# A gated-attention and ternary-FFN kernel: the low-rank products of the first FFN layer moved from 128-row to paired 64-row matmuls, with new orders of work on every engine

## The chip, the cores and the metric

One core of a Trainium2 chip runs the kernel; the metric is the device time of one execution in microseconds (us). The engines are PE (TensorE, matmuls; its weight loads are a row of their own, PEld), DVE (VectorE), ACT (ScalarE), POOL (GpSimd) and SP (SyncE, which here only issues DMAs). Each works through its own list in order, and semaphores tie the lists together.

## What is computed

For a sequence batch `x` of 8 x 1024 x 256, layer-normed to `xn`, the result is `x + attention(xn) + ffn(xn)`. Cut to what matters:

```python
# attention, 16 heads of 16, decayed by a gate, causal
S = cumsum(K V^T * R / Gc, axis=1) * Gc
attention = (Q . S) @ Wo.T
# ffn; tern() rounds each weight to -1, 0 or 1 with a scale for each row
h = xn @ tern(w_fc).T + gate * (xn @ v.T @ fast_b.T @ u.T)      # v has 16 rows: low rank
r = maximum(h, 0)
ffn = (r * r) @ tern(w_proj).T
```

The low-rank term is the one that changes: `z = xn @ v.T` has 16 columns for each token, and it is multiplied with a 16 x 1024 matrix `fast_b.T @ u.T` to be added to the hidden layer of 1024.

## The kernel before

The 8192 tokens are cut into 32 units of 256 (`b` from 0 to 7, `u` from 0 to 3), each of two chunks of 128. The steps of one unit are spread over several rounds: in round (b, u), called a slot, PE finishes the attention of the next unit (`values`, `state_updates`, `carried`), makes the scores of the one after it, the projections `queries_t`, `keys` and `values_gates` of the third one, the first FFN layer of the next (`hidden`), and the second FFN layer and the output projection of the present one (`projected`, `attn_projected`). Each engine has its list written out: a `prologue` (weight preparation, and units 0 to 3 in part), `slot` for 27 rounds, and an `epilogue`. No engine looks ahead in its list; what stands first and waits holds up all behind it.

Most operands are split into two f16 parts, high and low, so that products keep their precision. The low-rank product does so in the rows of one matmul: `rank_w` holds in rows 0 to 47 the high, the high and the low part of the 16 x 1024 matrix, `z_stack` the low, the high and the high part of `z`; all other of the 128 rows are zero. `hidden(b, u, q)` makes quarter q of the hidden layer in bank `hid_a` (q even) or `hid_b` (q odd): for each of two blocks of 128 hidden features, four matmuls with `xt_h` and `xt_l` (L2418) and one with `rank_w` (L2420). So a unit has 8 low-rank matmuls over all 128 rows, each with 256 columns. ACT's `rectified` (L1142) reads the bank, and `hidden` waits until the same bank was read.

`z` reaches `z_stack` by ACT `z_high` (L1099), DVE `z_low` (L1800) and a DMA transpose that SP issues (`turn_z`, L519).

`values` (L2384) and `state_updates` (L2361) use the array in four column strips: four matmuls with 32 columns of weights stand side by side. `rank_products` (L2180) uses 16 rows of it. All other matmuls use 128 x 128.

The start-up: DMAs bring weights and the first units in; ACT takes the scales of the ternary weights (`fc_sums`, L1230; `proj_sums`, L1238); POOL compares the weights with them (`fc_highs` L829, `fc_lows` L821, `proj_highs` L842, `proj_lows` L836), 256 or 1024 elements at a time, and also does `normalise` (L672), `xt_low` (L679), `columns_low` (L849), `split_decay` (L731) and `weigh_values` (L719), whose result `v_pad` the first `values` needs. SP issues `turn_keys` (L558), `stack_queries` (eight DMAs, L492) and `stack_keys` (four, L571) for each unit; scores need both stacks.

## Time and profile before

| | us |
|---|---|
| median of 3 runs | 637.83 (637.13 to 639.09) |
| span of the profiled execution | 637.8 |
| PE busy | 620.1 (97%) |
| PE weight loads busy | 545.8 (86%) |
| DVE busy | 528.7 (83%) |
| ACT busy | 443.3 (70%) |
| POOL busy | 387.3 (61%) |
| L2420, the low-rank matmuls, busy | 34.9 for each of two banks, 128 matmuls each |

The profiled execution's span is the time of the runs within 0.01%, so nothing lies around it that the sum has to add. Matmuls overlap: one takes 0.27 us from its start to its end, but the next starts 0.11 us after it where nothing stands in the way. So what a matmul costs is read from the start of the next, or from the chain of waits, which counts only the time that each piece adds to the end. Times in the rows are us from the span's start.

### The profile page before, as it was taken

How to read it: one execution, taken by the hardware profiler on the slowest of the kernel's cores; microseconds unless marked ns; L12 is line 12 of the kernel's file. 1: busy time of each engine (PE TensorE's matmuls, PEld its weight loads, DVE VectorE, ACT ScalarE, POOL GpSimd, SP SyncE). 2: the span in 40 equal slices, each digit the busy share in tenths (PEclk: the TensorE clock that was granted, in tenths of full speed). 3: DMA queues.
4: the chain of work that ended last, by engine and by line, in shares of the span. 5: the costliest groups of instructions: out<-in, count | busy, mean ns of one | idle time of the engine just before them, and what ended most of it. 6: DMA issues, size and time to landing. Idle time of an engine off the chain costs nothing.

```text
span 637.8 us, 21397 instructions
## 1 busy us (share of the span) xinstructions
PE 620.1 (97%) x7710; PEld 545.8 (86%) x7710; DVE 528.7 (83%) x1241; ACT 443.3 (70%) x1036; POOL 387.3 (61%) x505
## 2 busy tenths in 40 slices
PE   7789999999999999999999999999999999999997
PEld 7667888888888888888888888888888888888886
DVE  7678978899888888898789988798988887897863
ACT  4568766677776667776666767775777766677664
POOL 4896666555656665556566565655565665666454
PEclk7689999999999999999999999999999999999999
DMA  9446656886796887866788887668887477775631
GB/s 303 104 97 107 131 106 147 136 145 131 139 147 109 141 138 130 143 133 128 121 145 132 132 146 145 125 106 136 134 143 151 117 137 131 135 130 124 115 54 51
DMA packets 190361, 83.31 MB, mean 131 GB/s; under 512 B 121888, under 2 KB 189728, under 8 KB 190256
## 3 DMA queue, kind: packets, MB, share of 16 engines
q1 hardware_dynamic: 188016, 79.32, 68.4%
q10 hardware_dynamic: 2240, 2.62, 1.3%
q8 instruction: 62, 1.02, 0.8%
q14 instruction: 43, 0.35, 0.2%
HBM read 12.43 MB, written 8.39 MB: 33 GB/s over the span
## 4 chain that ended last, share of the span: by engine, by line
PE 89%; POOL 4%; issue 2%; DMA 2%; SPq 1%; DVE 1%; ACT 1%; ACTq 0%; DVEq 0%; POOLq 0%
PE y_bank L2447 17%; PE attn_bank L2384 9%; PE hid_b L2418 8%; PE hid_a L2418 8%; PE front_b L2313 7%; PE y_bank L2462 7%; PE front_b L2272 7%; PE front_a L2294 6%; PE attn_bank L2397 4%; PE score_a L2346 4%; PE score_b L2346 4%; PE hid_b L2420 2%; PE hid_a L2420 2%; PE score_b L2361 2%; POOL sq_l L821 1%
## 5 line engine op out<-in xcount | busy, mean ns | idle before, releaser
L1871 DVE TENSOR_TENSOR sq_l<-relu_sq,sq_h 128x512 f16<-128x512 f32 x128 | 115.8, 907 | 3.7 <-ACT relu_sq L1162 2.6
L2447 PE MATMUL y_bank<-wproj_t,sq_h 128*128 128x256 f16 x504 | 117.0, 273 | 0.2 <-DVE sq_l L1871 0.2
L2447 PE MATMUL y_bank<-wproj_t,sq_l 128*128 128x256 f16 x504 | 117.0, 273 | 0.0
L1829 DVE TENSOR_TENSOR masked<-score_a,shapes_sb 128x512 f32<-128x512 f32 x128 | 88.2, 689 | 29.6 <-PE score_a L2346 29.0
L1829 DVE TENSOR_TENSOR masked<-score_b,shapes_sb 128x512 f32<-128x512 f32 x128 | 87.5, 684 | 14.0 <-PE score_b L2346 13.7
L746 POOL TENSOR_TENSOR state_diag<-state,state_mask 128x256 f32<-128x256 f32 x56 | 46.8, 836 | 70.7 <-DVE state L1847 34.3
L1153 ACT ACTIVATE sq_h<-relu_sq 128x512 f16<-128x512 f32 x128 | 79.0, 618 | 0.9
L1162 ACT ACTIVATE relu_sq<-relu_sq 128x512 f32<-128x512 f32 x128 | 78.7, 616 | 0.8 <-DVE sq_l L1871 0.7
L2418 PE MATMUL hid_b<-xt,wfc_t 128*128 128x256 f16 x512 | 73.6, 273 | 0.0
L2418 PE MATMUL hid_a<-xt,wfc_t 128*128 128x256 f16 x512 | 73.4, 273 | 0.1
L672 POOL TENSOR_SCALAR xn<-x_sb,neg_mean,rstd 128x256 f32<-128x256 f32 x64 | 42.3, 662 | 50.1 <-DVE rstd L1723 49.9
L679 POOL TENSOR_TENSOR xn<-xn 128x512 f16<-128x512 f32 x31 | 35.9, 1159 | 58.7 <-ACT xn L985 58.7
L2384 PE MATMUL attn_bank<-masked,v_pad 128*32 128x128 f32 x2048 | 68.4, 274 | 0.6 <-POOL v_pad L719 0.6
L719 POOL TENSOR_TENSOR v_pad<-vg,write 128x256 f32<-128x256 f32 x64 | 38.6, 624 | 42.8 <-DVE write L1818 42.8
L2313 PE MATMUL front_b<-wvg_h,xt 128*128 128x304 f16 x256 | 61.6, 299 | 3.1 <-DVE wvg_l L1561 2.8
L1142 ACT ACTIVATE relu_sq<-hid_b,hid_scale 128x256 f32<-128x256 f32 x128 | 53.6, 473 | 13.4 <-PE hid_b L2420 13.2
L2384 PEld LDWEIGHTS attn_bank<-masked,v_pad 128*32 128x32 f32 x2048 | 52.9, 110 | 7.2 <-issue 6.1
L1047 ACT ACTIVATE vg<-front_b 128x304 f32<-128x304 f32 x64 | 27.5, 430 | 42.1 <-PE front_b L2313 42.1
L1001 ACT ACTIVATE q<-front_b 128x512 f16<-128x512 f32 x32 | 19.1, 596 | 53.3 <-PE front_b L2272 51.8
L766 POOL TENSOR_TENSOR attn_l<-attn,attn_h 128x256 fp32r<-128x256 f32 x64 | 55.8, 874 | 0.2
L1142 ACT ACTIVATE relu_sq<-hid_a,hid_scale 128x256 f32<-128x256 f32 x128 | 52.5, 460 | 4.3 <-PE hid_a L2420 4.3
L2447 PEld LDWEIGHTS y_bank<-wproj_t,sq_h 128*128 128x128 f16 x504 | 49.3, 98 | 6.2 <-DVE sq_l L1871 0.5
(224 smaller groups left out, 1656.9 us busy)
## 6 DMA issues: line engine op xcount, KB each, us to landing
q_diag<-q SPq DMA_DIRECT2D x256, 64.0 KB, 2.8
k_stack<-k SPq DMA_DIRECT2D x128, 128.0 KB, 4.3
x_sb<-in_x SPq DMA_DIRECT2D x32, 256.0 KB, 3.2
out_y<-y_both SPq DMA_DIRECT2D x31, 256.0 KB, 3.2
relu_sq<-in_w_fc ACTq DMA_DIRECT2D x1, 1024.0 KB, 11.5
pj_nat<-in_w_proj ACTq DMA_DIRECT2D x1, 1024.0 KB, 14.2
y_both<-in_w_qk ACTq DMA_DIRECT2D x1, 512.0 KB, 5.1
w_stage<-in_w_qkvz_t SPq DMA_DIRECT2D x1, 512.0 KB, 6.7
```

What stands on the lines that cost most here:

```text
L746: nc.gpsimd.tensor_tensor(state_diag[:].rearrange("p t (g s e) -> p (t g) s e", s=2, e=HD), lanes.unsqueeze(2).to_broadcast([P, KT * 4, 2, ...
L766: nc.gpsimd.tensor_tensor(attn_l[:, u % 2, c], attn[:, c], attn_h[:, u % 2, c].bitcast(F32), ALU.subtract).then_inc(attn_l_done, 1)
L1142: last = nc.scalar.activation(relu[:, n, half], hid_bank[n][:, half], ACT.Relu, scale=hid_scale[:, 2 * q + i:2 * q + i + 1])
L1153: nc.scalar.activation(sq_h[:, q], relu[:, q % 2], ACT.Square).then_inc(sq_h_done, 1)
L1162: nc.scalar.activation(sq[:, n], relu[:, n], ACT.Square).then_inc(sq_done, 1)
L1829: nc.vector.tensor_tensor(masked[:, c, g].rearrange("p (h n) -> p h n", h=4), score_bank[g % 2][:].rearrange("p (h n) -> p h n", h=4), cau ...
L1871: nc.vector.tensor_tensor(sq_l[:, q], sq[:, n], sq_h[:, q], ALU.subtract).then_inc(sq_l_done, 1)
L2313: last = mm(front_b[:, 0:VG], part[:, at, c, t], w[:, t], start=(n == 0), stop=(n == 3 * KT - 1), skip_group_check=True)
L2346: last = mm(score_bank[g % 2][:, i * 2 * P:(i + 1) * 2 * P], k_stack[:, par, g, c, i], q_diag[:, par, 2 * g + i, :, c * P:(c + 1) * P], st ...
L2384: last = mm(attn_bank[32 * q:32 * q + 32, (c * KT + half) * P:(c * KT + half + 1) * P], v_pad[:, par, c, 8 * half + 2 * q + odd], masked[: ...
L2418: mm(place, wfc_t[:, t, j * P:j * P + P], part[:, at, :, t], start=(t == 0 and part is xt_h), stop=False)
L2447: last = mm(out_part(b, u, c), part[:, q, at:at + P], wproj_t[:, 2 * q + i], start=(q == i == n == 0 and (c == 0 or last_of_all(b, u))), s ...
```

## The change

- The low-rank products leave `hidden` for a step of their own, `low_rank_part(b, u, q)` for q = 0 and q = 2. It issues four matmuls of 64 rows: for each i, one on rows 0 to 63 into `hid_a` and one on rows 64 to 127 into `hid_b`. `hidden` then adds its eight matmuls onto what stands there.
- `low_rank_part` waits until both banks were read (`relu_done` up to the quarter before), for `z_turned`, and in the first unit for the weights. `hidden` waits for nothing any more.
- `z16`, `rank_nat` and `rank_w` hold the parts twice, in rows 0 to 47 and 64 to 111: ACT `z_high` writes four blocks of 16 columns in place of two, DVE `z_low` two in place of one, `rank_rows` and `rank_low` have twice as many instructions.
- `state_updates` waits itself for `v_pad` and `k_tok`, `proj_sums` for `write_sums`, and POOL's `xt_low(0, 1)` for unit 0's.
- The lists of all engines are new: slot, prologue and epilogue. SP loads x five units ahead in place of four and turns `z` one slot later, first in its list. In the slot, PE has `hidden(*nxt, 0)` between `values` and `carried`, and both `low_rank_part`s stand apart. In the prologues ACT begins with `fc_sums` and `proj_sums`, DVE has `fc_scales` ahead of `scalars_of(0, 0)` (in the slot it has `write_factors` behind `unit_out` and `stats_of`), and POOL has `fc_highs(0)` ahead of `normalise(0, 0, 0)`.

```diff
--- before.py
+++ after.py
...
             def slot(b, u):
-                nxt, prev, after = unit_after(b, u, 1), unit_after(b, u, -1), unit_after(b, u, 2)
-                load(*unit_after(b, u, 4))
+                nxt, after = unit_after(b, u, 1), unit_after(b, u, 2)
+                turn_z(*nxt)
                 turn_tokens(*unit_after(b, u, 3))
                 stack_keys(*after)
                 turn_decays(*nxt)
-                turn_z(*after)
                 spread_totals(*after)
                 store(*unit_after(b, u, -2))
+                load(*unit_after(b, u, 5))
                 stack_queries(*unit_after(b, u, 3))
                 turn_keys(*unit_after(b, u, 3))
...
             def prologue():
+                load(1, 1)
                 load(0, 3)
+                load(1, 0)
+                turn_tokens(0, 1)
                 turn_keys(0, 0)
                 stack_queries(0, 0)
-                turn_tokens(0, 1)
                 stack_keys(0, 0)
-                load(1, 0)
                 turn_z(0, 0)
...
             def prologue():
+                clear_even_queries(0)
                 clear_first()
-                clear_odd_values()
-                clear_even_queries(0)
                 clear_even_queries(1)
                 clear_rank()
+                fc_highs(0)
                 normalise(0, 0, 0)
                 normalise(0, 0, 1)
                 columns_low(0)
-                columns_low(1)
-                fc_highs(0)
+                fc_lows(0)
                 normalise(0, 1, 0)
                 normalise(0, 1, 1)
+                columns_low(1)
+                normalise(0, 2, 0)
                 xt_low(0, 1)
-                fc_lows(0)
                 fc_highs(1)
+                normalise(0, 2, 1)
                 fc_lows(1)
                 proj_highs(0)
                 proj_highs(1)
                 proj_lows(0)
+                sums_before(0, 0)
                 proj_lows(1)
-                sums_before(0, 0)
-                normalise(0, 2, 0)
-                normalise(0, 2, 1)
                 xt_low(0, 2)
...
-                nc.scalar.activation(z16[:, u % 2, :, RANK:3 * RANK].rearrange("p c (s k) -> p c s k", s=2),
-                                     vg[:, u % 2, :, D:LOGITS].unsqueeze(2).to_broadcast([P, CH, 2, RANK]),
+                nc.scalar.activation(z16[:, u % 2].rearrange("p c (s k) -> p c s k", k=2 * RANK)[:, :, :, 0:RANK],
+                                     vg[:, u % 2, :, D:LOGITS].unsqueeze(2).to_broadcast([P, CH, 4, RANK]),
                                      ACT.Copy).then_inc(z_h_done, 1)
...
             def prologue():
-                rstd_guess(0, 0)
-                causal_taken()
-                ident_taken()
-                columns_high(0)
-                first_high()
-                columns_high(1)
                 fc_sums(0)
                 fc_sums(1)
+                proj_sums()
+                rstd_guess(0, 0)
+                columns_high(0)
                 rstd_guess(0, 1)
+                columns_high(1)
+                first_high()
+                rstd_guess(0, 2)
...
-                rows, cols = slice(2 * RANK, 3 * RANK), slice(512 * i, 512 * i + 512)
                 dve.wait_ge(rank_taken, i + 1)
-                nc.vector.scalar_tensor_tensor(out=rank_w[rows, cols], in0=score_bank[i][rows], scalar=rank_fit[rows],
-                                               in1=rank_w[rows, cols], op0=ALU.mult,
-                                               op1=ALU.subtract).then_inc(rank_low_done, 1)
+                for side in range(2):
+                    rows = slice(64 * side + 2 * RANK, 64 * side + 3 * RANK)
+                    to = rank_w[rows, 512 * i + 256 * side:512 * i + 256 * side + 256]
+                    last = nc.vector.scalar_tensor_tensor(out=to, in0=score_bank[i][rows, 256 * side:256 * side + 256],
+                                                          scalar=rank_fit[rows], in1=to, op0=ALU.mult,
+                                                          op1=ALU.subtract)
+                last.then_inc(rank_low_done, 1)
...
-                nc.vector.tensor_tensor(z16[:, u % 2, :, 0:RANK], vg[:, u % 2, :, D:LOGITS],
-                                        z16[:, u % 2, :, RANK:2 * RANK], ALU.subtract).then_inc(z_l_done, 1)
+                sides = z16[:, u % 2].rearrange("p c (s k) -> p c s k", s=2)
+                nc.vector.tensor_tensor(sides[:, :, :, RANK:2 * RANK],
+                                        vg[:, u % 2, :, D:LOGITS].unsqueeze(2).to_broadcast([P, CH, 2, RANK]),
+                                        sides[:, :, :, 0:RANK], ALU.subtract).then_inc(z_l_done, 1)
...
                 mask(*after, 1, 1)
+                unit_out(*nxt)
+                stats_of(*unit_after(b, u, 5))
                 write_factors(*after)
                 mask(*after, 1, 2)
-                unit_out(*nxt)
...
             def prologue():
+                clear_odd_queries(0)
                 clear_sums()
-                clear_even_values()
-                clear_odd_queries(0)
+                clear_odd_queries(1)
+                row_maxima()
                 stats_of(0, 0)
-                row_maxima()
                 write_switch()
                 waits_for_stats(0, 0)
                 moments_of(0, 0)
+                head_powers()
+                stats_of(0, 1)
+                fc_scales()
+                write_columns()
+                decay_columns()
                 scalars_of(0, 0)
-                head_powers()
-                decay_columns()
-                refine_rstd(0, 0)
-                write_columns()
-                scale_columns(0)
-                gate_maxima()
-                scale_columns(1)
-                stats_of(0, 1)
-                token_maxima()
                 waits_for_stats(0, 1)
                 moments_of(0, 1)
+                scale_columns(0)
+                scale_columns(1)
+                refine_rstd(0, 0)
+                scalars_of(0, 1)
+                stats_of(0, 2)
...
+            def low_rank_part(b, u, q):
+
+                if not exists(b):
+                    return
+                if started(upto(b, u, 4, q) - 1):
+                    pe.wait_ge(relu_done, upto(b, u, 4, q) - 1)
                 pe.wait_ge(z_turned[u % 2], turned_upto(b, u))
                 if first_of_all(b, u):
                     pe.wait_ge(fc_taken_done, 4)
                     pe.wait_ge(rank_low_done, 2)
                 for i in range(2):
+                    for side in range(2):
+                        j, rows = 2 * (q + side) + i, slice(64 * side, 64 * side + 64)
+                        mm(hid_bank[side][:, i * UNIT:(i + 1) * UNIT], rank_w[rows, j * P:j * P + P],
+                           z_stack[rows, u], start=(i == 0), stop=False, skip_group_check=True)
+
+            def hidden(b, u, q):
+
+                if not exists(b):
+                    return
+                at = nth(b, u) % TBUFS
+                bank = hid_bank[q % 2]
+                for i in range(2):
                     j = 2 * q + i
                     place = bank[:, i * UNIT:(i + 1) * UNIT]
                     for t in range(KT):
                         for part in (xt_h, xt_l):
-                            mm(place, wfc_t[:, t, j * P:j * P + P], part[:, at, :, t],
-                               start=(t == 0 and part is xt_h), stop=False)
-                    last = mm(place, rank_w[:, j * P:j * P + P], z_stack[:, u], start=False, stop=True)
+                            last = mm(place, wfc_t[:, t, j * P:j * P + P], part[:, at, :, t],
+                                      start=False, stop=(t == KT - 1 and part is xt_l), skip_group_check=True)
                 last.then_inc(hid_full, 1)
 
             def out_part(b, u, c):
@@ -2466,190 +2487,202 @@
                 last.then_inc(y_full, 1)
...
             def slot(b, u):
-                nxt, prev, after = unit_after(b, u, 1), unit_after(b, u, -1), unit_after(b, u, 2)
+                nxt, after = unit_after(b, u, 1), unit_after(b, u, 2)
                 values(*nxt, 0)
                 state_updates(*nxt)
+                low_rank_part(*nxt, 0)
                 values(*nxt, 1)
+                hidden(*nxt, 0)
                 carried(*nxt, 0)
+                cumulate(*after)
                 queries_t(*unit_after(b, u, 3))
+                carried(*nxt, 1)
                 projected(b, u, 0)
-                carried(*nxt, 1)
-                cumulate(*after)
-                hidden(*nxt, 0)
-                hidden(*nxt, 1)
+                keys(*unit_after(b, u, 3))
                 scores(*after, 0, 0)
                 scores(*after, 0, 1)
                 values_gates(*unit_after(b, u, 3), 0)
-                keys(*unit_after(b, u, 3))
+                projected(b, u, 1)
                 scores(*after, 0, 2)
+                projected(b, u, 2)
                 scores(*after, 0, 3)
+                hidden(*nxt, 1)
+                scores(*after, 1, 0)
+                projected(b, u, 3)
+                scores(*after, 1, 1)
+                values_gates(*unit_after(b, u, 3), 1)
+                low_rank_part(*nxt, 2)
+                scores(*after, 1, 2)
+                scores(*after, 1, 3)
                 hidden(*nxt, 2)
-                scores(*after, 1, 0)
-                projected(b, u, 1)
-                values_gates(*unit_after(b, u, 3), 1)
-                scores(*after, 1, 1)
-                projected(b, u, 2)
-                scores(*after, 1, 2)
-                projected(b, u, 3)
-                scores(*after, 1, 3)
+                hidden(*nxt, 3)
                 attn_projected(b, u)
-                hidden(*nxt, 3)
...
                 values(0, 1, 0)
+                hidden(0, 1, 3)
                 state_updates(0, 1)
+                carried(0, 1, 0)
+                cumulate(0, 2)
                 values(0, 1, 1)
-                carried(0, 1, 0)
-                queries_t(0, 3)
-                cumulate(0, 2)
-                projected(0, 0, 2)
...
             def epilogue():
                 values(7, 3, 0)
+                low_rank_part(7, 3, 0)
+                projected(7, 2, 0)
                 state_updates(7, 3)
+                carried(7, 3, 0)
+                hidden(7, 3, 0)
+                hidden(7, 3, 1)
+                projected(7, 2, 1)
                 values(7, 3, 1)
-                hidden(7, 3, 0)
-                carried(7, 3, 0)
-                hidden(7, 3, 1)
-                projected(7, 2, 0)
-                projected(7, 2, 1)
+                low_rank_part(7, 3, 2)
+                projected(7, 2, 2)
+                projected(7, 2, 3)
+                hidden(7, 3, 2)
                 carried(7, 3, 1)
-                projected(7, 2, 2)
-                hidden(7, 3, 2)
-                projected(7, 2, 3)
                 attn_projected(7, 2)
```

## Rows read from the trace of the kernel before

**Rows 1.** The page's chain of work that ended last: shares of the span by engine.

```profile
PE 89%; POOL 4%; issue 2%; DMA 2%; SPq 1%; DVE 1%; ACT 1%; ACTq 0%; DVEq 0%; POOLq 0%
```

**Rows 2.** Stretches: length, PE, PEld, DVE, ACT, POOL busy, granted clock, DMA share, GB/s.

```profile
20.00:30.00 10.00, 6.63 (x39) 4.94 (x37) 7.29 (x23) 5.47 (x13) 8.62 (x11) 0.66 0.44 103
30.00:40.00 10.00, 7.48 (x68) 5.83 (x67) 6.59 (x20) 5.93 (x13) 10.00 (x9) 0.84 0.61 106
...
90.00:430.00 340.00, 339.29 (x4298) 300.75 (x4297) 293.69 (x675) 243.72 (x569) 205.87 (x274) 1.00 0.76 134
```

**Rows 3.** Chain of waits in one slot: start, us added, what.

```profile
302.67 0.11 PE hid_b L2420
...
303.33 1.01 PE attn_bank L2384 x32
...
304.78 0.87 PE attn_bank L2384 x32
305.65 0.64 PE attn_bank L2397 x4
...
308.48 0.45 PE attn_bank L2397 x4
```

**Rows 4.** PE's order of time at two changes of the array's shape: start, us, what.

```profile
303.05 0.27 PE L2420 MATMUL hid_b<-z_stack,rank_w 128*128 128x256 f16 x1
303.25 0.41 PE L2384 MATMUL attn_bank<-masked,v_pad 128*32 128x128 f32 x6
...
19.84 0.49 PE L2272 MATMUL front_b<-xt,wqk 128*128 128x256 f16 x3
20.26 0.53 PE L2180 MATMUL score_a<-low_rank_sb 16*128 16x48 f32 x3
```

**Rows 5.** Chain of waits in the start-up, after the first column-strip matmuls.

```profile
53.92 0.33 PE score_a L2346 x2
```

**Rows 6.** ACT's order of time in the start-up, with the idle time before and its releaser.

```profile
13.38 0.42 ACT L1230 ACTIVATE sq_h<-relu_sq 128x256 f16<-128x256 f32 x1 [0.74 <-DMA relu_sq<-in_w_fc]
...
16.58 0.19 ACT L973 ACTIVATE log_var<-var_eps 128x2 f32<-128x2 f32 x1
...
27.04 1.05 ACT L1238 ACTIVATE y_both<-pj_nat 128x1024 f16<-128x1024 f32 x1
```

**Rows 7.** POOL's order of time in the start-up.

```profile
9.15 1.10 POOL L672 TENSOR_SCALAR xn<-x_sb,neg_mean,rstd 128x256 f32<-128x256 f32 x2 [4.40 <-DVE rstd L1723]
...
17.37 3.63 POOL L829 TENSOR_SCALAR sq_h<-relu_sq,fc_scale 128x256 f16<-128x256 f32 x4 [3.50 <-DVE fc_inv L1582]
...
23.46 1.16 POOL L679 TENSOR_TENSOR xn<-xn 128x512 f16<-128x512 f32 x1 [1.39 <-ACT xn L985]
...
35.45 5.67 POOL L842 TENSOR_SCALAR y_both<-pj_nat,pj_scale 128x1024 f16<-128x1024 f32 x2
...
50.24 1.22 POOL L719 TENSOR_TENSOR v_pad<-vg,write 128x256 f32<-128x256 f32 x2
...
54.16 1.04 POOL L731 COPY decay_halves<-decay 128x1024 uint16<-128x1024 uint16 x1
```

**Rows 8.** SP's order of time in the start-up: what its queue issues.

```profile
20.14 1.34 SPq L558 DMA_TRANSPOSE k<-k_tok  x1
22.28 5.19 SPq L492 DMA_DIRECT2D q_diag<-q  x8
...
28.87 2.54 SPq L571 DMA_DIRECT2D k_stack<-k  x4
```

**Rows 9.** DMA issues by line: count, KB each, median us from issue to landing.

```profile
k_stack<-k SPq DMA_DIRECT2D x128, 128.0 KB, 4.3
```

**Rows 10.** PE's order of time in the start-up.

```profile
40.38 0.38 PE L2346 MATMUL score_a<-q_diag,k_stack 128*128 128x256 f16 x2
...
51.52 1.08 PE L2384 MATMUL attn_bank<-masked,v_pad 128*32 128x128 f32 x32 [0.59 <-POOL v_pad L719]
```

**Rows 11.** Who waited for whom: us in total, times, longest.

```profile
POOL v_pad L719 <- DVE write L1818: 42.8, 31, 5.2
```

More of the change, by code:

```diff
@@ L793, in slot @@
                 attn_high(*nxt, 0)
[L794 to L795 removed]
+                diagonal_state(*after, 0)
             def clear_first():
@@ L909, in prologue @@
+                normalise(1, 1, 1)
+                diagonal_state(0, 1, 0)
+                attn_low(0, 0, 1)
+                sums_before(0, 2)
+                attn_high(0, 1, 0)
+                attn_high(0, 1, 1)
+                split_decay(0, 2)
+                residual(0, 0)
                 diagonal_state(0, 1, 1)
-                attn_low(0, 0, 0)
-                sums_before(0, 2)
-                attn_low(0, 0, 1)
-                output_low()
                 weigh_values(0, 2, 0)
-                split_decay(0, 2)
+                xt_low(1, 1)
@@ L2556, in prologue @@
+                scores(0, 1, 0, 2)
+                values_gates(0, 2, 1)
+                projected(0, 0, 1)
+                scores(0, 1, 0, 3)
+                scores(0, 1, 1, 0)
+                hidden(0, 1, 0)
+                hidden(0, 1, 1)
+                queries_t(0, 3)
                 scores(0, 1, 1, 1)
-                values_gates(0, 2, 0)
+                low_rank_part(0, 1, 2)
+                projected(0, 0, 2)
+                hidden(0, 1, 2)
                 scores(0, 1, 1, 2)
-                values_gates(0, 2, 1)
@@ L2581, in prologue @@
-                hidden(0, 2, 0)
+                hidden(0, 2, 1)
                 scores(0, 2, 1, 1)
+                projected(0, 1, 0)
+                queries_t(1, 0)
+                projected(0, 1, 1)
                 scores(0, 2, 1, 2)
-                attn_projected(0, 0)
                 scores(0, 2, 1, 3)
-                queries_t(1, 0)
+                projected(0, 1, 2)
                 values(0, 2, 0)
+                cumulate(0, 3)
                 state_updates(0, 2)
+                carried(0, 2, 0)
```

640 lines of the change are left out of this document (318 added, 322 removed).

## The prediction, made blind

> **What bounds the kernel now.** I read the chain of waits first: PE adds 89% of it and no other engine more than 4% [rows 1]. Then the stretches: from 90 to 430 us PE is busy for 339.29 of 340 us at the full granted clock (1.00, the 2.4 GHz level), while DVE has 294 us of work there [rows 2]. So in the steady part time is PE's own work, and a step taken off another engine is worth nothing. Only the start-up differs: from 20 to 40 us PE is busy for 6.6 and 7.5 us of each 10, at a granted clock of 0.66 and 0.84, a mixture of the 1.2 and the 2.4 GHz level, while POOL is busy for 8.6 and all of 10 [rows 2]; there POOL's list sets the end, and the first `values` waits for its `v_pad` at 51.52 us [rows 10]. Two questions decide, then: what PE saves in each unit, and when PE comes to its steady work.
>
> **Part 1: the pairs, and the array's changes of shape.** A low-rank matmul adds 0.11 us to the chain [rows 3]. Eight a unit make 0.88 us, in 32 units 28 us. Two at once on two halves make four steps of 0.11 us, so 0.44 us a unit is saved, 14.1 us in all, if nothing else is paid. Side by side works here for column strips: 32 matmuls of `values` add 0.87 us, 0.03 each [rows 3].
>
> But something else is paid whenever the array changes its shape. Going in: the last `hid_b` matmul starts at 303.05, the first strip matmul at 303.25, 0.20 us later instead of 0.11, and the first block of `values` adds 1.01 us where the second one, with strips before it, adds 0.87 [rows 3, 4]. So 0.09 to 0.14 us is lost. Coming out: `carried` adds 0.64 us right behind the strips and 0.45 us elsewhere, 0.19 lost [rows 3]; two f16 score matmuls behind strips add 0.33 us instead of 0.22, 0.11 lost [rows 5]. No 64-row shape is in this trace, but there is one other with fewer rows: of three `queries_t` matmuls that end after 0.49 us (0.27 plus two steps of 0.11), the last starts at 20.06, and `rank_products`, on 16 rows, starts at 20.26: again 0.20 us and not 0.11 [rows 4]. So rows cost the same as strips on the way in. For the 64-row pairs the bounds are 0 (they change nothing) and 0.14 in and 0.19 out; I take 0.10 in and 0.11 out, the f16 rows.
>
> What this makes of the new order, place by place:
> - `low_rank_part` between two 128 x 128 steps (`values_gates` and `scores`): 0.10 + 2 x 0.11 + 0.11 = 0.43 us, for the 0.44 us that four old matmuls took. The gain is eaten.
> - `low_rank_part` between `state_updates` and `values`, strips on both sides: 0.14 + 0.11 + 0.22 = 0.47 us for 0.44. In 27 slots a loss of 27 x 0.03 = 0.8 us.
> - In the slot `hidden` now comes behind the strips and `carried` later: 0.11 in place of 0.19 on the way out. Seven of the 27 units are the first of their batch and have no such `carried`, so a gain of 20 x 0.08 = 1.6 us.
> - In the prologue's units 0 to 3 and in the last unit, 128 x 128 steps now stand between `values` and `state_updates` or between the two `values`. The new lists have eight such insertions (1, 2, 2, 1 and 2), each with one more way out and in: 8 x 0.25 = 2.0 us lost.
>
> The sum is 0.8 - 1.6 + 2.0 = 1.2 us slower. The Trainium skill speaks on both sides. "TensorEngine Tiling (Array Packing)", Key Properties, says that a change of tiling mode drains the engine, and a change of tile alone does not; the rows agree, with 0.09 us for a change to 16 rows. "TensorE: Matmul & The Clock Gate", Part 3, gives a pack of tiles as one matmul's time plus some 4 ns for each further tile, without a drain; by that alone the saving would be 14 us, which is a rival below.
>
> **Part 2: the start-up.** ACT now begins with `fc_sums`. The weights' DMA lands at 13.38 in the trace, and the sums end at 16.58 [rows 6]; nothing in the change moves that DMA forward, and SP's new early loads stand behind the others. Then come two passes of `proj_sums` of 1.05 us [rows 6], so ACT reaches unit 0's `rstd_guess` at 18.7, and DVE too stands in `fc_scales` until 16.6, so the first `normalise` can't start before some 20.6 us (DVE's two `scale_columns` and the refinement stand behind), where it started at 9.15 [rows 7]. On POOL `fc_highs(0)` starts as before, at 17.4, but what it did before that now comes behind. Its list from 17.4, each duration from its row [rows 7]: `fc_highs(0)` 3.63 to 21.0, `normalise(0,0)` 1.10 to 22.1, `columns_low(0)` (as many elements as `xt_low`, 1.16) to 23.3, `fc_lows(0)` 3.63 to 26.9, `normalise(0,1)` 1.10 to 28.0, `columns_low(1)` to 29.2, half a `normalise` and `xt_low(0,1)` to 30.9, the second halves of `fc_highs` and `fc_lows` and another half `normalise` to 38.7, `proj_highs` 5.67 to 44.4, `proj_lows` and the short `sums_before` to 50.6, then `xt_low(0,2)` 1.16, `split_decay` 1.04 and `weigh_values` 1.22 to 54.0. So `v_pad` comes at 54.0 in place of some 51.5: 2.5 us later, the lower bound.
>
> The other chain goes over SP. `keys(0,0)` needs `columns_low(1)`, 29.2. With 1.3 us at the full clock or 2.6 at half for its 12 matmuls, and the copies by ACT and DVE (an estimate of 1.7 us, three passes over 128 x 512 like those of POOL but faster), `turn_keys` is issued at 32.5 to 33.5. Behind it in the queue stand 1.34 us of its own issue, 5.19 of `stack_queries` and 2.54 of `stack_keys`, to about 42; the last of those is issued 0.6 us earlier and lands 4.3 us later [rows 8, 9]: 45 to 46 us. `turn_z(0,0)`, behind them, lands about then too. The first `scores` and `low_rank_part`, which were free to start at 40.38 [rows 10], are thus 5 us later. From there to `values` PE took 11.1 us [rows 10], in which it waited some 1.5 us, mostly for POOL's comparisons. So 45.5 + 9.6 = 55.1, and it restarts from a wait: stretches like this one were granted 0.66 and 0.84 [rows 2], which costs 0 to 3 us. I take 56.5, so 5 us later; the bounds are 2.5 (POOL alone) and 8. As PE has the same work left from there in both kernels, and does not wait in the steady part, this goes to the end in full.
>
> **Part 3: what costs nothing while it is covered.** `z_high` and `z_low` write twice the columns: off the path, as ACT and DVE have room [rows 2]. The doubled `rank_rows` and `rank_low` end before 45 us, under the SP chain. `low_rank_part` waits for `relu_done` of the quarter before, of the previous unit for q = 0; behind it on PE stand `values` and all of the slot. Its cover is `attn_projected`, `values` (1.0 us) and `state_updates` against two short ACT passes. `turn_z` now comes first in SP's slot, past the load and three other issues; it waits for `z_low` of the slot before, which stands ahead of `keys_low`, for which SP waits anyway. `load` moves behind `store` and waits for `residual`, first in POOL's list; behind it stand `stack_queries` and `turn_keys`, five more us of issue. `proj_sums`' wait for `write_sums` is long over. If one of these covers fails, it is the third rival.
>
> **The sum.** The span of 637.8 us is the median of the runs: 637.8 + 1.2 + 5 = **644 us**. With the bounds of part 2 alone 641.5 to 647.
>
> **The rivals.**
> - Faster: 64-row pairs don't drain the array. For it: strips overlap almost perfectly [rows 3], and half of the rows is the nearest to the full shape. Against it: the 16 rows did drain [rows 4]. Then `low_rank_part` costs 0.22 us everywhere, 14.1 us less and 0.8 us less at the strips: 644 - 14.9 = 629 us. It decides for faster as soon as a change costs under 0.05 us. Chance 0.15. If only one of going in and out drains, half of that: 636.5 to 637, chance 0.08.
> - The start-up costs nothing, because ACT's and DVE's waits are shorter than read: 639 us. Against it: the DMA's landing is in the row [rows 6]. Chance 0.07.
> - New waits in the slots. `weigh_values` already waits for `write_factors` in 31 units, 42.8 us in all [rows 11]; in DVE's slot `write_factors` now stands behind `unit_out` and `stats_of`, about 1.3 us later, and the next `values` needs `v_pad`. If a slot loses 0.3 us, 27 x 0.3 = 8: 652 us. For it: DVE is busy for 0.86 of the steady part [rows 2]. Against it: PE has the last scores, two `hidden` and `attn_projected` in between. Chance 0.14.
> - The two halves don't run at once: 0.22 us more in each of 64 parts, 14 us: 658 us. Chance 0.07.
>
> **How the numbers follow.** The likeliest case, 644, has 0.49. Within 0.3% (635.9 to 639.7; about what a measurement of this kernel can tell from no change) lie the start-up at no cost and most of the one-sided drain. Faster is the first rival with a little of its half: 0.18; same 0.12; slower 0.70. The range runs from 629, the first rival, to 652, the slots' waits; outside lie the 658, half of the 652 case and part of the 629 case, together under 0.2. The likeliest case's own range is 641 to 648.
>
> **What would show it.** Right: in the chain `low_rank_part` adds 0.4 to 0.5 us for its four matmuls, with 0.2 us from the last matmul before it to its first; within a pair the second starts at once. `keys(0,0)` starts near 29 us and the first scores at 45 to 46; the steady slots keep the length that they had. Wrong: pairs that follow at 0.11 us on both sides (629), first `normalise` well before 20 us (the start-up), or PE idle before `values` for `v_pad` in each slot (652).

## The result, and the profile after

| | before | after |
|---|---|---|
| time, median (lowest to highest) | 638.46 us (637.13 to 639.72) | 647.38 us (646.24 to 648.63) |
| ratio to before | 1 | 1.0136, 95% interval 1.011 to 1.0162 |
| span of the profiled execution | 637.8 us | 644.9 us |
| first strip matmul of unit 0 | 51.52 | 57.16 (+5.6) |
| from there to the first `values` of unit 4 | 67.0 | 68.9 (+1.9) |
| from there to the first `values` of unit 30 | 482.1 | 479.0 (-3.1) |
| from there to the end | 37.2 | 39.9 (+2.7) |

The changed kernel is slower by 1.1 to 1.6%. The four stages add up to the 7.1 us between the two spans. Of the 3.1 us won in the steady units, 1.5 us are a stall in the traced execution of before, which that of after does not have: one slot of 20.19 us, where the others in its place of a batch take 18.68; PE waited in it for a transposed x. It is this line of who waited for whom, from 425 to 445 us of before (us in total, times, longest):

```profile
PE front_b L2272 <- DMA xt<-xn: 1.3, 1, 1.3
```

**The pairs.** The chain of waits of after in one slot (start, us added, what); L2426 is `low_rank_part`, L2396 `values`, L2440 `hidden`, L2409 `carried`:

```profile
306.24 0.21 PE hid_a L2426
306.45 0.00 PE hid_b L2426
306.45 0.10 PE hid_a L2426
306.56 0.00 PE hid_b L2426
306.56 0.32 PE score_a L2356 x2
306.88 0.22 PE score_b L2356 x2
...
310.29 1.01 PE attn_bank L2396 x32
...
311.75 0.21 PE hid_a L2426
...
312.07 1.01 PE attn_bank L2396 x32
313.08 0.98 PE hid_a L2440 x8
314.06 0.45 PE attn_bank L2409 x4
...
328.88 1.01 PE attn_bank L2396 x32
```

The second matmul of a pair adds 0.00 us: the two halves do run at once. But the first pair adds 0.21 and not 0.11, and the scores behind the part add 0.32 where the next ones add 0.22. So 0.10 us is lost going in and 0.10 coming out, and a part between 128 x 128 steps adds 0.41 us to the path; four old matmuls took 0.44. Between strips it adds 0.21 + 0.11 and makes the second `values` 1.01 instead of 0.87: 0.46. The slot, from one first `values` to the next, is 18.59 us (310.29 to 328.88); before it was 18.67 (303.33 in [rows 3] to 322.00, this line of before's chain):

```profile
322.00 1.01 PE attn_bank L2384 x32
```

In PE's order of time (start, us, engine, line, what) the first pair of that part, on 64 rows each, starts at once:

```profile
306.17 0.28 PE L2426 MATMUL hid_a<-z_stack,rank_w 64*128 64x256 f16 x1
306.17 0.28 PE L2426 MATMUL hid_b<-z_stack,rank_w 64*128 64x256 f16 x1
```

**The start-up.** POOL's and PE's order of time in after (the idle time before a step and its releaser in brackets), and one stretch (length, PE, PEld, DVE, ACT, POOL busy, granted clock, DMA share, GB/s):

```profile
16.91 3.64 POOL L832 TENSOR_SCALAR sq_h<-relu_sq,fc_scale 128x256 f16<-128x256 f32 x4 [13.05 <-DVE fc_inv L1584]
20.54 1.08 POOL L673 TENSOR_SCALAR xn<-x_sb,neg_mean,rstd 128x256 f32<-128x256 f32 x2
```

```profile
29.57 1.73 PE L2304 MATMUL front_a<-wqk,xt 128*128 128x256 f16 x12
...
43.70 0.43 PE L2323 MATMUL front_b<-wvg_h,xt 128*128 128x304 f16 x1 [2.08 <-DVE q L1739]
...
47.56 0.28 PE L2426 MATMUL hid_a<-z_stack,rank_w 64*128 64x256 f16 x1
...
57.16 0.65 PE L2373 MATMUL score_b<-v_pad,k_tok 128*32 128x64 f32 x32
```

```profile
40.00:52.00 12.00, 9.09 (x67) 6.19 (x67) 10.34 (x30) 9.15 (x21) 11.21 (x8) 0.86 0.52 107
```

The first `normalise` starts at 20.54 where it started at 9.15 [rows 7], `keys(0,0)` at 29.57, and the strips at 57.16 where they started at 51.52 [rows 10].

### The profile page after: what moved, and what is told of

Same layout as the page of the kernel before. It is cut to its first block, busy times and chain, and to the rows that moved or that the text cites. A ratio compares the mean times of both kernels' runs of the same rounds, so it can differ in the third digit from the quotient of the medians.

```text
span 644.9 us, 21368 instructions
## 1 busy us (share of the span) xinstructions
PE 618.2 (96%) x7710; PEld 525.3 (81%) x7710; DVE 516.2 (80%) x1244; ACT 445.1 (69%) x1036; POOL 401.0 (62%) x505
## 4 chain that ended last, share of the span: by engine, by line
PE 85%; DVE 4%; DMA 3%; SPq 3%; POOL 2%; issue 2%; ACT 1%; ACTq 0%; POOLq 0%; DVEq 0%
PE y_bank L2468 16%; PE attn_bank L2396 9%; PE hid_a L2440 9%; PE hid_b L2440 8%; PE front_b L2323 7%; PE y_bank L2483 6%; PE front_b L2282 6%; PE front_a L2304 6%; PE score_a L2356 4%; PE score_b L2356 4%; PE attn_bank L2409 3%; PE hid_a L2426 3%; PE score_b L2373 2%; DMA relu_sq<-in_w_fc 2%; SPq L492 1%
## 5 line engine op out<-in xcount | busy, mean ns | idle before, releaser
L1881 DVE TENSOR_TENSOR sq_l<-relu_sq,sq_h 128x512 f16<-128x512 f32 x128 | 120.6, 949 | 2.3 <-ACT relu_sq L1164 2.3
L1164 ACT ACTIVATE relu_sq<-relu_sq 128x512 f32<-128x512 f32 x128 | 77.2, 620 | 3.6 <-DVE sq_l L1881 3.6
L2396 PE MATMUL attn_bank<-masked,v_pad 128*32 128x128 f32 x2048 | 69.2, 276 | 0.0
L2440 PE MATMUL hid_a<-xt,wfc_t 128*128 128x256 f16 x512 | 66.6, 273 | 0.0
L2440 PE MATMUL hid_b<-xt,wfc_t 128*128 128x256 f16 x512 | 66.4, 273 | 0.0
L762 POOL TENSOR_TENSOR attn_h<-attn,ones 128x256 fp32r<-128x256 f32 x64 | 59.2, 925 | 3.5 <-DVE attn L1868 3.5
L2396 PEld LDWEIGHTS attn_bank<-masked,v_pad 128*32 128x32 f32 x2048 | 52.0, 109 | 10.9 <-issue 6.5
L769 POOL TENSOR_TENSOR attn_l<-attn,attn_h 128x256 fp32r<-128x256 f32 x64 | 57.5, 899 | 0.1
L2440 PEld LDWEIGHTS hid_a<-xt,wfc_t 128*128 128x128 f16 x512 | 47.9, 98 | 10.6 <-issue 5.4
L2440 PEld LDWEIGHTS hid_b<-xt,wfc_t 128*128 128x128 f16 x512 | 49.9, 98 | 6.0 <-issue 0.2
```

Of the source, the lines that this page charges most:

```text
L762: nc.gpsimd.tensor_tensor(attn_h[:, u % 2, c], attn[:, c], ones[:].unsqueeze(1).to_broadcast([P, KT, P]), ALU.mult).then_inc(attn_h_done, 1)
L769: nc.gpsimd.tensor_tensor(attn_l[:, u % 2, c], attn[:, c], attn_h[:, u % 2, c].bitcast(F32), ALU.subtract).then_inc(attn_l_done, 1)
L1164: nc.scalar.activation(sq[:, n], relu[:, n], ACT.Square).then_inc(sq_done, 1)
L1881: nc.vector.tensor_tensor(sq_l[:, q], sq[:, n], sq_h[:, q], ALU.subtract).then_inc(sq_l_done, 1)
L2396: last = mm(attn_bank[32 * q:32 * q + 32, (c * KT + half) * P:(c * KT + half + 1) * P], v_pad[:, par, c, 8 * half + 2 * q + odd], masked[: ...
L2440: last = mm(place, wfc_t[:, t, j * P:j * P + P], part[:, at, :, t], start=False, stop=(t == KT - 1 and part is xt_l), skip_group_check=True)
```

## The experiments

Theory: the pairs' saving is paid back by the changes of shape, and the loss lies in the start-up and the orders around the slots. Rivals: the pairs save their 14 us in a steady place and the orders hide it; or the pairs lose by themselves.

### The pairs alone, and the orders alone

Before, with the pairs put right ahead of `hidden` 0 and 2:

```diff
+                low_rank_part(*nxt, 0)
                 hidden(*nxt, 0)
...
+                low_rank_part(*nxt, 2)
                 hidden(*nxt, 2)
```

> The lists of before on all engines; only the low-rank products are paired, each part right ahead of the `hidden` of quarter 0 or 2, so with 128 x 128 steps on both sides. Theory (the saving of 0.22 us a part is eaten by two changes of the array's shape, the loss of the change comes from the orders): a part adds 0.41 to 0.43 us where four old matmuls took 0.44, so 64 x (-0.03 to 0) = -2 to 0: 636.5 to 638.5 us. Rival 'pairs save in a steady place and the new orders hide it': -14, 624 us. Rival 'the pairs themselves are the loss' (their wait for both banks, the doubled z and rank rows): 643 to 647 us.

Measured: **780.34 us**, ratio 1.222 (1.2193 to 1.2246). No theory had that. Who waited for whom, the chain in two slots, and the stretches behind two of the waits:

```profile
PE hid_a L2422 <- ACT relu_sq L1142: 101.9, 33, 3.9
```

```profile
306.38 1.32 PE front_a L2302 x12
...
311.42 0.28 PE hid_a L2422
...
311.81 0.98 PE hid_a L2436 x8
...
333.31 1.57 PE hid_a L2436 x8
```

```profile
311.40:320.00 8.60, 8.58 (x95) 7.41 (x99) 5.63 (x11) 4.98 (x12) 3.83 (x6) 1.00 0.91 166
...
332.90:337.00 4.10, 4.09 (x23) 2.85 (x24) 0.69 (x1) 0.00 (x0) 0.34 (x1) 0.58 0.96 122
```

A pair writes into both banks, so the part for quarters 2 and 3 waits until the relu of quarter 1 has emptied the second; an old matmul waited for one bank. In before's order only some 3 us of PE's work lie between `hidden` 1 and `hidden` 2, and ACT does that relu behind the copies of `keys`, `decay_t` and `xt`. So the chain leaves PE for 3.7 us in these slots (307.70 to 311.42); PE does two pairs of scores in the first 0.4 and waits for the other 3.3, 102 us in all. After most of the waits the granted clock falls: to 0.58, a mixture of the 1.2 and 2.4 GHz levels, over 4.1 us in the second slot, where `hidden` takes 1.57 us instead of 0.98, while after the same wait of 3.3 us in the first it stays at 1.00. These falls make up the other 40 us: of the slots in one place of a batch those with a fall take 23.69 us and the one without 22.02, and the trace has 24 falls from 52 us on, which at 1.7 us each are 40 (an estimate from the slots of this trace). "TensorEngine Tiling (Array Packing)", Restrictions and Gotchas, in the Trainium skill says that row tiles write to different PSUM banks, can't access the same one at a time, and that software has to synchronise them. No run here puts both halves into one bank; the trace gives the price of the two banks where the order has no room for them.

After, with the low-rank product as before (one matmul at the end of each tile, no pairs):

```diff
-                low_rank_part(*nxt, 0)
...
+                    last = mm(place, rank_w[:, j * P:j * P + P], z_stack[:, u], start=False, stop=True)
```

> The lists of after on all engines; the low-rank product as before, one 128-row matmul at the end of each output tile, no pairs. Theory: in a slot of after the two parts cost some 0.46 and 0.41 us against 0.88 for eight old matmuls, so nothing changes: 647 us, 646 to 649. Rival 'pairs save, the orders lose': 661 us. Rival 'the pairs are the loss': 638 to 641 us.

Measured: **647.25 us**, ratio 1.0137 (1.0115 to 1.0159): the same as after. Its slot is 18.57 us against 18.59. So with the new orders the pairs neither save nor cost, and the whole loss is the orders'. Part of these orders is what gives the pairs their two empty banks: in after ACT does the relu of quarter 1 soon after `hidden` 1, from 304.82 to 305.65, ahead of the part at 306.24. Pairs for all four quarters can't be had in before's order without the wait, and the new order is slower with and without them.

### What a part pays

After, with one move in the slot:

```diff
-                low_rank_part(*nxt, 0)
                 values(*nxt, 1)
+                low_rank_part(*nxt, 0)
                 hidden(*nxt, 0)
```

> After, with one move in the slot: `low_rank_part` 0 stands behind the second `values` and not ahead of it, so between strips and 128 x 128 steps instead of between strips on both sides. Theory (the change of shape is the price, and the way out of the strips is paid anyway): 0.14 us less in each of 27 slots, -3.8: 643.6 us, 643 to 645; the slot of 18.59 us becomes 18.45. Rival (a 64-row part pays its changes wherever it stands, or `hidden` 0 behind it waits): 647 us.

Measured: **643.42 us**, ratio 1.0069 (1.0034 to 1.0104), and a slot of 18.45 us, as expected. Its chain:

```profile
310.13 0.87 PE attn_bank L2396 x32
311.00 0.21 PE hid_a L2426
```

The second `values` is back at 0.87. The matmuls are the same in number and kind; only one change of shape is gone, and with it 0.14 us a slot. So the change of shape is the price. Against the kernel with these orders and no pairs (18.57) the slot is 0.12 us shorter: with one change less, the pairs pay.

### The start-up

Before, with the sums over `w_fc` first (ACT `fc_sums` and `proj_sums`, DVE `fc_scales` with `write_columns` and `stats_of(0, 1)`, POOL `fc_highs(0)`), no pairs and no other change of order:

```diff
+                fc_sums(0)
+                fc_sums(1)
+                proj_sums()
                 rstd_guess(0, 0)
...
+                fc_highs(0)
                 normalise(0, 0, 0)
```

> Before, with one thing of the new start-up alone: ACT does `fc_sums` and `proj_sums` ahead of the first `rstd_guess`, DVE `fc_scales` ahead of unit 0's `scalars_of`, POOL `fc_highs(0)` ahead of the first `normalise`; no pairs, all else as before. Theory (everything of unit 0 waits for the DMA of `w_fc`, and this is the start-up's loss): the first `normalise` starts at 20.5 in place of 9.15, the strips of unit 0 at 56.5 to 57.5 in place of 52.4, slots unchanged: 643 us, 642 to 644.5. Rival (another order costs it: `keys` behind `rank_products` and `queries_t`, SP's, DVE's): 637.5 to 639.5 us.

Measured: **648.01 us**, ratio 1.0156 (1.0132 to 1.0179). PE's and POOL's order of time:

```profile
20.70 1.09 POOL L672 TENSOR_SCALAR xn<-x_sb,neg_mean,rstd 128x256 f32<-128x256 f32 x2
...
60.95 1.08 PE L2385 MATMUL attn_bank<-masked,v_pad 128*32 128x128 f32 x32 [0.60 <-POOL v_pad L719]
```

The first `normalise` starts at 20.70 as in after; the strips start 9.4 us later than in before, and the slots are unchanged. The cause is right and the size was not: by itself this order costs 9.4 us, and the rest of the new start-up gives some 4 us of it back.

The opposite edit, after with the heads of before's lists, took two trials; on ACT, for instance:

```diff
-                fc_sums(0)
-                fc_sums(1)
-                proj_sums()
                 rstd_guess(0, 0)
+                causal_taken()
+                ident_taken()
                 columns_high(0)
...
+                fc_sums(0)
+                fc_sums(1)
```

> The lists of after, but the head of each prologue in the order of before: PE up to the first `values_gates(0, 1, 0)`, ACT up to `keys(0, 1)`, DVE up to `keys_low(0, 1)`, POOL up to `weigh_values(0, 0, 1)`, SP up to `stack_keys(0, 1)`; pairs and slots as in after. Theory (the 5 to 6 us before the first `values` come from the order at the start, the sums over `w_fc` put first): strips of unit 0 start at 51.5 to 52.5 in place of 57.2, and the time falls by 5 to 6: 641.8 us, 641 to 643. Rival (the doubled rank rows and z, or the pairs' wait for both banks, make the first scores late): 646 to 647 us.

Measured: **646.38 us**, ratio 1.0119 (1.0085 to 1.0153), strips at 56.63. The trial decides nothing: PE waited for a relu that stood, where the two lists were joined, behind `xt_high(0, 2)` on ACT.

```profile
PE hid_a L2426 <- ACT relu_sq L1144: 5.9, 1, 5.9
```

> After with longer heads of the order of before than in the first trial, so that the relu of unit 0's quarters no longer stands behind `xt_high(0, 2)` on ACT, nor the comparisons behind `scalars_of(0, 3)` on DVE: ACT up to `proj_taken(1)`, DVE up to `mask(0, 0, 1, 3)`, POOL up to `split_decay(0, 0)`, SP up to `turn_decays(0, 0)`, PE as in the first trial. Theory (the order at the start is the loss): strips of unit 0 at 51.5 to 53.5 in place of 57.2, 642 us, 641 to 643.5. Rival (pairs cost it: both banks of `hidden` must be free for the second part of unit 0, so PE waits for the relu of quarter 1 whatever the order): 645 to 647 us.

Measured: **643.84 us**, ratio 1.0092 (1.0073 to 1.0111), strips at 54.14. 3.0 of the 5.6 us come back. The rest are waits again, two of them here:

```profile
PE y_bank L2251 <- ACT wproj_t L1260: 2.6, 1, 2.6
...
PE hid_a L2426 <- ACT relu_sq L1144: 1.8, 1, 1.8
```

The second is the pairs' wait for quarter 1 once more. It does not make the pairs a cause of after's own start-up, where PE has no such wait: without pairs, in the kernel of the orders alone, the strips start at 58.24, and with pairs in before's lists, the first kernel above, at 51.87, only 0.35 us later than in before. Whether another joint of the lists would give all 5.6 us back stays open.

### The insertions between strips

After, with `values`, `state_updates` and `values` together again in units 0 to 3 and the last one, for instance

```diff
                 values(0, 3, 0)
                 state_updates(0, 3)
+                values(0, 3, 1)
                 carried(0, 3, 0)
                 cumulate(1, 0)
-                values(0, 3, 1)
```

> After, with `values`, `state_updates` and `values` put together again in units 0 to 3 and in the last unit, where the new order has 128 x 128 steps between them (eight insertions); the displaced steps directly behind. Theory (each insertion costs one more way into the strips and out, 0.25 us): -2.0, 645.4 us, 645 to 646. Rival (the inserted steps cover waits for masks and `state_diag`, which come back): 647 us or more.

Measured: **648.97 us**, ratio 1.0158 (1.0123 to 1.0192). Its start-up, which the edit does not touch, was 1.3 us longer (granted clock 0.72 from 40 to 52 us, where after had 0.86); from unit 0's strips to the end it took 587.9 us, after 587.8. Who waited for whom from 57 to 130 us, and from 605 us on, in this kernel:

```profile
PE attn_bank L2409 <- POOL state_diag L749: 1.2, 1, 1.2
PE score_b L2373 <- DVE masked L1839: 0.9, 1, 0.9
...
PE hid_a L2426 <- ACT relu_sq L1144: 0.6, 1, 0.6
```

The third is at the end, the other two in units 0 to 3; none of them is in after at its place. In these two stretches PE waits 5.8 us in all, in after 4.6. The rival holds: the inserted steps stand where PE would otherwise wait, and taking them out gains nothing.

### A place where pairs pay

Behind the strips a way out is paid anyway, and `carried` need not stand there. First the move without pairs, in before's lists:

```diff
                 values(*nxt, 1)
+                hidden(*nxt, 0)
                 carried(*nxt, 0)
...
                 cumulate(*after)
-                hidden(*nxt, 0)
                 hidden(*nxt, 1)
```

> The kernel before with one move on PE in the slot: `hidden` 0 directly behind the second `values`, ahead of `carried`; no pairs. Theory (an fp32 `carried` behind strips loses 0.19 us, an f16 step 0.11): 20 x -0.08 = -1.6: 637 us, 636 to 638. Rival (the way out costs the same for both): 638.5 us. With the paired kernel of the same order it also gives what pairs behind strips save by themselves: theory 0.12 us a slot, 3 to 4 us in all.

Measured: **639.69 us**, ratio 1.0026 (1.001 to 1.0042). Its chain:

```profile
306.44 0.54 PE hid_a L2418 x4
...
307.64 0.45 PE attn_bank L2397 x4
...
312.27 0.94 PE front_b L2313 x6
```

`carried` falls from 0.64 to 0.45 and `hidden` pays 0.10, as expected; but `values_gates` rises from 0.77 to 0.94, and the slot is 18.75, longer than before's 18.68, so the theory's gain does not come. The next kernel shows why. It has the same order and pairs for quarters 0 and 1:

```diff
                 values(*nxt, 1)
+                low_rank_part(*nxt, 0)
                 hidden(*nxt, 0)
...
+                    if whole:
                         last = mm(place, rank_w[:, j * P:j * P + P], z_stack[:, u], start=False, stop=True,
```

(`whole` holds for quarters 2 and 3.)

> The lists of before; only quarters 0 and 1 are paired, and the slot issues that part and `hidden` 0 directly behind the second `values`, ahead of `carried`; quarters 2 and 3 keep the 128-row matmul. Theory: the way from the strips out is paid anyway, so only one more change is paid, and `carried` no longer stands behind strips: a slot pays 0.10 + 0.22 + 0.11 us where it paid 0.19 + 0.44, so -0.20 in 20 slots, -0.12 in the 7 at the start of a batch, some -0.1 in each other unit: 633 us, 632 to 635. Without any price of a change of shape 629 or less; if the pairs cost something of their own, 638 or more.

Measured: **651.14 us**, ratio 1.0198 (1.0171 to 1.0225). Waits and chain:

```profile
PE hid_a L2421 <- ACT relu_sq L1142: 6.8, 3, 4.3
PE front_b L2320 <- DVE q L1736: 5.1, 25, 0.2
```

```profile
303.20 0.46 PE attn_bank L2404 x4
...
303.74 0.61 ACT q_t L1012
...
304.44 0.70 DVE q L1736
...
305.19 0.95 PE front_b L2320 x6
```

ACT can overwrite `q_t` only when `carried` 1 has read it, and `values_gates` needs the bank of `q`: 1.53 us from the end of `carried` 1, and with `hidden` 0 moved ahead PE has only 1.34 us of work there. In the prologue the pairs wait for the relu again (6.8 us). So the next kernel has pairs in the 27 slots alone, and `projected` 0 behind `carried` 1:

```diff
                 queries_t(*unit_after(b, u, 3))
-                projected(b, u, 0)
                 carried(*nxt, 1)
                 cumulate(*after)
+                projected(b, u, 0)
                 hidden(*nxt, 1, True)
```

> Before, with pairs for quarters 0 and 1 in the 27 slots alone, directly behind the second `values`, where two banks are free; quarters 2 and 3, the prologue and the last unit keep the 128-row matmul (each tile's rows stand in one half, zeros in the other). So that `values_gates` does not wait for `queries_low`, as it did with half the pairs, `carried` 0, `queries_t` and `carried` 1 follow `hidden` 0, and `projected` 0 comes behind them. Theory: 0.43 us for pairs and ways in and out where 0.19 + 0.44 was paid, -0.20 in 20 slots and -0.12 in 7: -4.8, 633.4 us, 632.5 to 635; the slot of 18.68 becomes 18.48. Rival (the next late thing, `state_diag` for `carried` 1 or the copy of `q`, eats it): 637 us or more.

Measured: **636.80 us**, ratio 0.9976 (0.9952 to 1.0). Slots of 18.48, but many of 18.56, where `carried` 1 waits for `state_diag`. DVE, POOL and PE in one slot, in order of time:

```profile
360.53 0.69 DVE L1883 TENSOR_TENSOR sq_l<-relu_sq,sq_h 128x512 f16<-128x512 f32 x1
360.54 1.28 POOL L746 TENSOR_TENSOR state_diag<-state,state_mask 128x256 f32<-128x256 f32 x1 [3.13 <-issue]
...
361.96 0.68 PE L2409 MATMUL attn_bank<-q_t,state_diag 128*128 128x128 f32 x4 [0.25 <-POOL state_diag L746]
```

Two ways to give it more room. With `cumulate` and `carried` 0 ahead of `hidden` 0:

```diff
                 low_rank_part(*nxt, 0)
+                cumulate(*after)
+                carried(*nxt, 0)
                 hidden(*nxt, 0, True)
-                carried(*nxt, 0)
                 queries_t(*unit_after(b, u, 3))
                 carried(*nxt, 1)
-                cumulate(*after)
```

> The kernel with pairs in the slots alone (before's lists), with `cumulate` and `carried` 0 directly behind the pairs and `hidden` 0 behind them, so that 2.2 us and not 1.3 lie between `carried` 0 and `carried` 1 and `state_diag` is always ready; pairs behind the strips of the last unit too. Theory (what was missing of the 0.20 us a slot were waits of 0.07 to 0.3 us for `state_diag`): slots of 18.48 and 18.25 us in place of 18.56 and 18.56, 26 x -0.10 = -2.6: 634 us, 633 to 635. Rival (`cumulate` now waits for `log_low`, or `values_gates` for the copy of `q`): 636 to 638 us.

Measured: **660.04 us**, ratio 1.0333 (1.0307 to 1.0359): the rival's wait, far dearer than it was priced, as `cumulate` now stands ahead of `log_low`.

```profile
PE front_a L2338 <- DVE log L1775: 19.5, 21, 1.3
```

With half of `projected` 0 ahead of `carried` 1, here against before:

```diff
                 values(*nxt, 1)
-                carried(*nxt, 0)
+                low_rank_part(*nxt, 0)
+                hidden(*nxt, 0, True)
+                carried(*nxt, 0)
                 queries_t(*unit_after(b, u, 3))
-                projected(b, u, 0)
+                projected(b, u, 0, (0,))
                 carried(*nxt, 1)
                 cumulate(*after)
-                hidden(*nxt, 0)
-                hidden(*nxt, 1)
+                projected(b, u, 0, (1,))
+                hidden(*nxt, 1, True)
```

> The kernel with pairs in the slots alone, with half of `projected` 0 (0.44 us) moved between `queries_t` and `carried` 1, so that `state_diag` (up to 1.28 us on POOL) has 1.75 us and not 1.31; 1.8 us remain between `carried` 1 and `values_gates`, which needs 1.53 for the copies of `q`; `cumulate` behind `carried` 1 as in before, where `log_low` is long done. Pairs behind the strips of the last unit too. Theory (all that was missing were waits for `state_diag`): slots of 18.03, 18.48, 18.48 and 18.25 us, 26 x -0.18 and -0.2 in the last unit against before, -4.9: 633 us, 632 to 634.5. Rival (the order stays pinched elsewhere): 636 to 637 us, slots of 18.55.

Measured: **633.87 us**, ratio 0.9916 (0.9884 to 0.9949): faster than both kernels. Slots of 18.03, 18.47, 18.48 and 18.25, where before has 18.14, 18.68, 18.68 and 18.46. Its chain:

```profile
304.01 0.21 PE hid_a L2426
...
304.33 0.98 PE hid_a L2447 x8
305.31 0.45 PE attn_bank L2409 x4
...
307.07 0.44 PE y_bank L2479 x4
307.50 0.45 PE attn_bank L2409 x4
```

No run has this order without pairs. The slot of 18.03 is the one in which there is no `carried`; its 0.11 us are the pairs' own, so of the 0.21 us that the others gain about half is the pairs' and the rest comes from `carried` away from the strips (an estimate from the slots).

## Why the prediction was right, and where it was not

- **What bounds the kernel** was read rightly: in the steady part time is PE's work; from 126 to 605 us of after no wait of PE is on record.
- **The price of a change of shape** held. 0.43 us was predicted for a part between 128 x 128 steps and 0.41 measured; 0.47 between strips and 0.46 measured; 0.08 us for `carried` away from the strips, 0.19 less there and 0.11 more on `hidden`. The first rival (no drain) and the last (no overlap) both fall by the same rows, 0.10 and 0.00. The steady units were to gain 0.8 us net and gained 1.6 without before's stall; by the kernel of the orders alone the orders win 0.09 us a unit and the pairs lose 0.02 (in the mean over a batch's four slots 18.49 before, 18.40 with the orders alone, 18.42 after).
- **The start-up** was to cost 5 and cost 5.6. The first steps held: `normalise` at 20.6 (20.54), `keys(0,0)` at 29.2 (29.57). POOL's list ended with `v_pad` at 55.0 where the sum has 54.0, and SP's chain came out too: `turn_z(0,0)` was issued at 42.80 and landed 3.4 us later, at 46.2, where the sum has 45 to 46. The step that failed is that PE waits for SP there: in after PE itself was later. It came to the first `low_rank_part` at 47.56 and to the first scores at 47.88, because it stood for 2.08 us before `values_gates(0,1,0)`, for `queries_low(0,1)` late in DVE's list, and then took 1.49 us for its six matmuls and 2.4 for the next `keys`, about half speed (0.78 and 1.31 in a slot). From there to the strips it took 9.3 us, near the 9.6 of the sum. So the sum's 1.4 us for the clock were paid, but ahead of the scores and not behind them. Where PE had the full clock from 40 to 52 us, in the kernel with the part behind the strips, it did wait for SP, as PE's order of time there shows:

```profile
47.22 0.28 PE L2426 MATMUL hid_a<-z_stack,rank_w 64*128 64x256 f16 x1 [0.31 <-DMA z_stack<-z]
```

- **The clock**, taken as 0 to 3 us, went with 1.9 us between three kernels with this start-up: the strips began at 56.57 us at a granted clock of 1.00 from 40 to 52 us, 57.16 at 0.86, 58.46 at 0.72. The 1.5 us of waits that the sum takes out of before's stretch are 1.2 in the trace, 0.3 of them for the comparisons and 0.6 for `v_pad`, so "mostly for POOL's comparisons" was misread; the sum moves by 0.3 us.
- **The insertions**, 8 x 0.25 = 2.0 us, were the wrong term. Units 0 to 3 and the tail lost 4.6 us, and the kernel of the orders alone loses the same there (68.8 and 40.0 us for the 68.9 and 39.9 of after), so it is not the pairs. Taking the insertions out gave nothing: of their 2.0 us some 1.2 came back as waits. In the tail PE waits 2.9 us in after against 1.2 in before, for masks, `state_diag` and `sq_l`: the other engines' lists there, which the prediction did not follow, are dearer. How the rest divides stays open.
- **The base** was mis-sized twice. Nearly every run shows some 1.8 us around the span (646.74 for a span of 644.9), which the prediction took as nothing, and the traced execution of before held the 1.5 us stall; the two nearly cancel. With the base 0.7 too low, units 0 to 3 and the tail 2.6, the start-up 0.6, and the slots 0.8 better than forecast, 3.1 of the 3.4 us between 644.0 and 647.4 are placed.
- **What costs nothing while it is covered** holds for after's slots, and the rival of new waits there (652) did not come: PE lost nothing to `v_pad`. But the wait for both banks, named there and put at nothing, with a cover worked out for quarter 0 alone, is what would have cost most: 102 us at quarter 2 where the order gives no cover.

## What to carry to other kernels

Count the changes of the array's shape, not only the matmuls: a short group in another shape pays on both sides, and half the matmuls save nothing where two changes cost as much as they did; put such a group beside work that changes shape anyway. A pair of row halves holds two banks at once, so find the place where two banks are empty before anything else, then look for what the move brings late (here a buffer that `carried` had to read, then `state_diag`, each within 0.3 us). Look twice at a step that waits for a late DMA and stands ahead of the first steps of everything else: here it cost 9.4 us by itself.

## What the runs showed of the hardware that was not expected

- The granted clock fell after most of PE's waits of 3.3 us, not after others of the same length (0.58 and 1.00, above). With waits of up to 1.3 us in 21 slots (the kernel with `cumulate` moved), 20 of them in this stretch, it was 1.00 throughout; length, PE to POOL busy, clock, DMA share, GB/s:

```profile
130.00:590.00 460.00, 441.11 (x5642) 386.09 (x5640) 365.53 (x880) 316.07 (x742) 258.54 (x351) 1.00 0.75 129
```

- One POOL operation took 0.73 or 1.28 us with the same shape. In before `state_diag` started at 306.43 and took 0.73, and DVE's `sq_l`, from 306.50, took 1.21; in the kernel with pairs in the slots alone `sq_l` started 0.01 us ahead and took 0.69, and `state_diag` took 1.28. Whichever came second was stretched by some 0.5 us. The earlier `sq_l` had started, the less: in the last kernel named `state_diag` took 1.24 us where `sq_l` had started 0.03 us before it, 1.10 at 0.18 and 0.87 at 0.41. "GPSIMD Engine Reference", Specifications, in the Trainium skill says that GpSimd shares its SBUF interface with VectorE and that DVE instructions with two SBUF inputs contend for it; `sq_l` has two, and the rows agree. No run was made that sets the two apart.
